# Mamba block with routed experts: a new order of all engines, with two normalisations, the first state and the low rows on other engines

### Which function is being tuned?

```python
def mamba_layer(h, l):                      # two layers, batch 8, 512 tokens, width 256
    u = layernorm(h) * ln_w[l] + ln_b[l]
    z, xBC, dt = split(u @ in_w[l].T, [512, 640, 8])
    dt = softplus(dt + dt_bias[l])
    xBC = silu(causal_conv(xBC, conv_w[l], taps=4) + conv_b[l])
    x, B, C = split(xBC, [512, 64, 64])     # 8 heads of 64, state 64
    state = exp(dt * A) * state + (dt * x) B^T      # scan over the tokens
    y = state C + D * x
    y = y * silu(z)
    y = y * rsqrt(mean(y * y) + eps) * rms_w[l]
    return y @ out_w[l].T + h

x = layernorm(x + mamba(x))
g = x @ gate_w + gate_b                     # 8 experts, the best 2, softmax of the two
x = layernorm(x + sum_over_2(weight * expert(x)))   # expert: silu-gated, 1024 hidden
```

### Which lines change?

The lists of fills are put in a new order. In each `body` the operands of a step are made one piece earlier or used one piece later: the product of B and C stands by itself (`chunk_cb`) and goes ahead of `chunk_b`, the decay scan and the mixing matrix of chunk k+1 go ahead of the second half of chunk k, the transpose of the gated rows (`chunk_c`) goes behind other work, and the output projection of a unit's last chunk (`chunk_d`) moves into the next step. The layer normalisation (`ln_apply`), that of the finished rows (`x1_apply`) and the copy of the first state move from VectorE to ScalarE; the low half of the transposed rows (`u_lows`) moves from VectorE to GpSimd. VectorE now makes the negated means, and GpSimd multiplies them with the reciprocal deviations.

```diff
-PLAIN = ["dt", "c4", "c0", "c1", "c2", "c3", "z0", "z1", "z2", "ln0", "ln1", "z3"]
-WITH3 = ["dt", "c4", "c0", "c1", "c2", "c3", "t0", "t1", "z0", "lg", "z1", "z2", "rk", "ln0", "ln1", "z3"]
+PLAIN = ["dt", "c4", "c0", "c1", "c2", "c3", "z0", "z1", "ln0", "ln1", "z2", "z3"]
+WITH3 = ["dt", "c4", "c0", "c1", "c2", "c3", "z0", "t0", "t1", "z1", "lg", "ln0", "ln1", "z2", "z3", "rk"]
...
 # TensorE, body
-                do_fills(st, ["dt", "c4", "c0"] * s1)
+                do_fills(st, ["dt", "c4"] * s1)
+                chunk_cb(c[1])
+                chunk_b(c[0])
+                if not st.first:
+                    chunk_d(Chunk(st, -1))
+                chunk_a(c[1])
+                do_fills(st, ["c0"] * s1)
                 if s1:
                     steps(st.u + 1, 1 - st.q)
-                chunk_b(c[0])
-                chunk_a(c[1])
+                chunk_z(c[1])
                 chunk_c(c[0])
-                chunk_z(c[1])
                 do_fills(st, ["c1"] * s1)
+                chunk_cb(c[2])
+                chunk_b(c[1])
                 chunk_d(c[0])
+                chunk_a(c[2])
                 do_fills(st, ["c2"] * s1)
...
-                do_fills(st, ["z2"] * s1 + ["rk"] * s3)
-                chunk_b(c[3])
                 if s1:
                     chunk_a(c[4])
+                do_fills(st, ["lg"] * s3 + ["ln0"] * s1)
                 chunk_c(c[3])
-                do_fills(st, ["ln0", "ln1"] * s1)
-                chunk_d(c[3])
-                do_fills(st, ["z3"] * s1)
+                do_fills(st, ["ln1", "z2", "z3"] * s1 + ["rk"] * s3)
...
 # ScalarE
+            def ln_apply(w, wq):
+                e.wait_ge(ln_rs, w + 1)
+                for k in range(NK):
+                    ins = e.activation(hln[:, wq, k, :], hln[:, wq, k, :], ACT.Identity, scale=rs[:, k:k + 1],
+                                       bias=nb[:, k:k + 1])
+                ins.then_inc(ln_done, 1)
+            def x1_apply(st):
...
+                for k in range(NK):
+                    ins = e.activation(x1b[:, wq, k, :], ob[:, wq, k, :], ACT.Identity, scale=rrs[:, k:k + 1],
+                                       bias=rnb[:, k:k + 1])
+                ins.then_inc(x1_ready, 1)
+            def first_state(c):
+                e.wait_ge(z_full, c.u6 + 1)
+                e.activation(state[0:DS, 0].rearrange("p h d -> p (h d)"), pz[0:DS, :], ACT.Copy).then_inc(z_free, 1)
...
 # VectorE, body
                     dt_first(st)
-                if not st.first:
-                    end_b(st)
+                scan(c[1])
+                chunk_mix(c[1])
                 if s1:
                     dt_last(st, ch1)
                     taps(st, "c4", ch1)
                 chunk_b2(c[0])
                 if st.first:
                     low_weights(1, late_w)
+                else:
+                    end_b(st)
                 if s1:
-                    taps(st, "c0", ch1)
                     weigh(st)
-                scan(c[1])
+                chunk_b1(c[1])
                 g_low(c[0])
+                if s1:
+                    taps(st, "c0", ch1)
                 if s3:
                     ch3 = s3_stats(st)
-                chunk_mix(c[1])
-                chunk_b1(c[1])
+                scan(c[2])
+                chunk_mix(c[2])
+                chunk_b2(c[1])
...
-                if s1:
-                    ln_apply(st.u + 2, st.q)
...
-                if s1:
-                    u_lows(st)
...
 # GpSimd
+            def u_lows(w, wq, st, names):
+                for d, name in enumerate(names):
+                    bank, before = st.fill(name)
+                    pool.wait_ge(a_free[bank], before + 1)
+                    pool.tensor_tensor(uT[:, wq, 1, d, :], uf[:, d, :], uT[:, wq, 0, d, :], ALU.subtract
+                                       ).then_inc(ul_ready, 1)
             def rsqrt_ln(w):
                 pool.wait_ge(ln_var, w + 1)
-                pool.tensor_tensor(rs, ve, half_neg[:, :], ALU.pow).then_inc(ln_rs, 1)
+                link(pool.tensor_tensor(rs, ve, half_neg[:, :], ALU.pow), ln_pow, w)
+                pool.tensor_tensor(nb, nm, rs, ALU.mult).then_inc(ln_rs, 1)
...
                 gated(c[3])
                 if not st.last:
                     operands(c[4])
                 scatter_before(st, 6, 8)
+                if not st.last:
+                    u_lows(st.u + 2, st.q, st, ("ln0", "ln1"))
```

More of the change, by code:

```diff
@@ L109, in __init__ @@
         self.epilogue = isinstance(u, int) and u >= MAMBA_UNITS
+        self.before_layer = 0 if isinstance(u, int) and u <= NB else layer
         self.next_layer = 1 if (layer == 1 or (isinstance(u, int) and u == NB - 1)) else 0
@@ L121, in __init__ @@
     def __init__(self, st, k):
-        ahead = 1 if k == NK else 0
-        self.k, self.u = k % NK, st.u + ahead
-        self.q = (st.q + ahead) % 2
+        self.k, self.u = k % NK, st.u + k // NK
+        self.q = (st.q + k // NK) % 2
         self.kq, self.n = k % 2, NK * self.u + self.k
-        self.layer = st.next_layer if ahead else st.layer
-        self.u6, self.st = (NCOUNT_Z * self.u), st
+        self.layer = (st.before_layer, st.layer, st.next_layer)[1 + k // NK]
+        self.u6, self.st, self.own = (NCOUNT_Z * self.u), st, k // NK == 0
     def use(self, kind):
@@ L321, in build @@
         ln_var = sem("ln_var")
+        ln_pow, r_pow = sem("ln_pow"), sem("r_pow")
         ln_rs = sem("ln_rs")
@@ L419, in turned @@
             def turned(v):
-                if v == 0:
-                    return 1, 1
-                return 0, 1 + 6 * v if v <= 10 else 69 + 8 * (v - 11)
+                if v < 2:
+                    names, half, last = FIRST, 0, "ln1" if v == 0 else "ln1n"
+                else:
+                    names = PLAIN if v - 2 <= NB else WITH3
+                    half, last = 7 + 6 * min(v - 2, NB + 1) + 8 * max(v - 3 - NB, 0), "ln1"
+                n = names.index(last)
+                return n % 2, half + n // 2 + 1
             def load_hln(w):
@@ L649, in chunk_a @@
             def chunk_a(c):
-                q, n, k = c.q, c.n, c.k
-                tk = slice(k * P, (k + 1) * P)
+                q, k = c.q, c.k
                 if k == 0:
@@ L656, in chunk_a, with chunk_cb @@
                 for t in range(NCT):
-                    ins = pe.transpose(pt[:, t * P:(t + 1) * P], xcT[:, q, t, tk], ident[:, :])
+                    ins = pe.transpose(pt[:, t * P:(t + 1) * P], xcT[:, q, t, k * P:(k + 1) * P], ident[:, :])
                 ins.then_inc(pt_full, 1)
-                at_least(pe, m_done, n)
+            def chunk_cb(c):
+                q, k = c.q, c.k
+                tk = slice(k * P, (k + 1) * P)
+                if k == 0:
+                    pe.wait_ge(xc_done, 5 * c.u + 1)
+                at_least(pe, m_done, c.n)
                 pe.matmul(CBT, bT[0:DS, q, tk], cT[0:DS, q, tk], start=True, stop=True).then_inc(cb_full, 1)
@@ L744, in body @@
                     turn_b(st.u + 1, 1 - st.q, c[0].n + 1)
-                chunk_b(c[1])
-                chunk_a(c[2])
+                chunk_z(c[2])
                 chunk_c(c[1])
-                chunk_z(c[2])
                 do_fills(st, ["c3"] * s1)
+                chunk_cb(c[3])
+                chunk_b(c[2])
                 chunk_d(c[1])
-                do_fills(st, ["t0", "t1"] * s3 + ["z0"] * s1)
-                chunk_b(c[2])
                 chunk_a(c[3])
+                do_fills(st, ["z0"] * s1 + ["t0"] * s3)
+                chunk_z(c[3])
                 chunk_c(c[2])
-                chunk_z(c[3])
-                do_fills(st, ["lg"] * s3 + ["z1"] * s1)
+                do_fills(st, ["t1"] * s3)
+                do_fills(st, ["z1"] * s1)
+                if s1:
+                    chunk_cb(c[4])
+                chunk_b(c[3])
                 chunk_d(c[2])
-                do_fills(st, ["z2"] * s1 + ["rk"] * s3)
-                chunk_b(c[3])
                 if s1:
                     chunk_a(c[4])
+                do_fills(st, ["lg"] * s3 + ["ln0"] * s1)
                 chunk_c(c[3])
-                do_fills(st, ["ln0", "ln1"] * s1)
-                chunk_d(c[3])
-                do_fills(st, ["z3"] * s1)
+                do_fills(st, ["ln1", "z2", "z3"] * s1 + ["rk"] * s3)
             def prologue(st):
@@ L771, in prologue @@
                 turn_b(0, 0, 0)
+                chunk_cb(Chunk(st, NK))
                 chunk_a(Chunk(st, NK))
@@ L777, in _, with epilogue @@
                 pe.transpose(IDENT4[:, n * P:(n + 1) * P], ident[:, :], ident[:, :])
-            schedule(pe, body, prologue, lambda st: do_fills(st, ONLY3))
+            def epilogue(st):
+                chunk_d(Chunk(st, -1))
+                do_fills(st, ONLY3)
+            schedule(pe, body, prologue, epilogue)
             def part(p, hl, first, n):
@@ L873, in ln_out @@
                 ins.then_inc(a_free[bank], 1)
+            def ln_apply(w, wq):
[5 more added lines that the diff above has]
```

(136 more changed lines are left out.)

11 lines of the change are left out of this document (3 added, 8 removed).

### What does the profiler show before the change?

One profiled execution on the slowest core, in us unless ns is written; L12 is line 12 of the kernel. 1 busy time (PEld: TensorE's weight loads), 2 busy tenths in 40 slices (PEclk: granted clock), 3 DMA queues, 4 the chain that ended last, 5 costly groups with the idle time before them and its releaser, 6 DMA issues.

```text
span 1686.3 us, 39852 instructions
## 1 busy us (share of the span) xinstructions
PE 1354.5 (80%) x13198; PEld 1040.0 (62%) x13199; DVE 1126.9 (67%) x2525; ACT 715.0 (42%) x1610; POOL 772.2 (46%) x667
## 2 busy tenths in 40 slices
PE   2788888888888787887786199999999999983950
PEld 1455555555555455454454189999999999982940
DVE  4888888888887878868876645555555555541546
ACT  2654455555553442443432044444444444430423
POOL 1254555555554455445566452523236050537424
PEclk9999999999999898788887599999999999995985
DMA  4222232332222132122031233313032231143125
GB/s 134 101 64 88 101 112 90 110 100 84 93 95 94 45 107 94 39 91 95 26 134 70 84 129 107 103 34 106 31 103 72 68 103 34 31 139 91 31 63 159
DMA packets 91846, 145.64 MB, mean 86 GB/s; under 512 B 13504, under 2 KB 73664, under 8 KB 91648
## 3 DMA queue, kind: packets, MB, share of 16 engines
q1 hardware_dynamic: 79776, 98.38, 17.9%
q0 software_dynamic: 12000, 46.41, 8.5%
HBM read 103.07 MB, written 41.68 MB: 86 GB/s over the span
## 4 chain that ended last, share of the span: by engine, by line
PE 53%; DVE 18%; issue 14%; POOL 8%; ACT 3%; DMA 1%; SPq 1%; DVEq 1%; POOLq 0%; ACTq 0%
PE pe L819 12%; PE pa L819 11%; PE py L831 11%; DVE arena L1179 4%; PE py L695 3%; DVE arena L1216 3%; PE pa L606 3%; PE pa L598 3%; PE pm L726 2%; POOL arena L1770 2%; ACT arena L871 1%; PE pt L797 1%; POOL arena L1760 1%; DVE arena L1224 1%; PE pz L701 1%
## 5 line engine op out<-in xcount | busy, mean ns | idle before, releaser
L819 PE MATMUL pe<-arena 128*128 128x128 f16 x3456 | 222.6, 221 | 34.1 <-issue 33.9
L819 PEld LDWEIGHTS pe<-arena 128*128 128x128 f16 x3456 | 203.0, 99 | 45.1 <-issue 44.5
L819 PE MATMUL pa<-arena 128*128 128x128 f16 x3456 | 218.2, 220 | 0.4 <-issue 0.4
L831 PE MATMUL py<-arena 128*128 x1728 | 202.1, 273 | 6.3 <-issue 3.9
L1066 ACT ACTIVATE arena<-pe,arena 128x128 f32<-128x128 f32 x576 | 164.3, 372 | 92.4 <-PE pe L819 90.8
L819 PEld LDWEIGHTS pa<-arena 128*128 128x128 f16 x3456 | 200.6, 98 | 0.5 <-issue 0.5
L1179 DVE SCALAR_TENSOR_TENSOR arena<-pa,arena 128x511 f32<-128x511 f32 (+2 forms) x240 | 178.1, 746 | 14.5 <-ACT arena L882 8.5
L831 PEld LDWEIGHTS py<-arena 128*128 128x128 f16 x1728 | 165.7, 98 | 26.2 <-issue 8.3
L1770 POOL TENSOR_TENSOR arena<-arena 128x512 f32<-128x512 f32 x64 | 81.3, 1270 | 197.6 <-DVE arena L1243 197.4
L1554 DVE SCALAR_TENSOR_TENSOR pm<-pa,arena 128x128 f32<-128x128 f32 x288 | 81.7, 352 | 123.6 <-ACT arena L1066 120.9
L726 PE MATMUL pm<-arena 128*128 128x256 f16 x768 | 112.3, 305 | 49.7 <-DVE arena L1152 49.7
(11 more groups left out here) (214 smaller groups left out, 2436.0 us busy)
## 6 DMA issues: line engine op xcount, KB each, us to landing
arena<-step_rows SPq DMA_DIRECT2D x64, 512.0 KB, 4.3
arena<-in_w_exp POOLq DMA_DIRECT2D x32, 768.0 KB, 4.7
arena<-queue SPq DMA_DIRECT2D x75, 128.0 KB, 2.0
answer<-arena SPq DMA_DIRECT2D x72, 128.0 KB, 1.7
arena<-in_x SPq DMA_DIRECT2D x16, 512.0 KB, 5.8
answer<-zeros SPq DMA_DIRECT2D x10, 512.0 KB, 4.7
arena<-h SPq DMA_DIRECT2D x9, 512.0 KB, 5.4
h<-arena SPq DMA_DIRECT2D x8, 512.0 KB, 2.9
```

The lines of the kernel that those rows point to most:

```text
L819: ins = pe.matmul(bank[:, f * P:(f + 1) * P], w_split[:, p, hl, d * 2 * FF + col:d * 2 * FF + col + P], x[:, r, d, :], start=(n == 0), sto ...
L831: ins = pe.matmul(py[:, 0:D], a[:, b, f, :], part(p, hl, W1N + f * D, D), start=(half == 0 and n == 0), stop=(half == 1 and n == len(passe ...
```

### What were the times without the change?

| | us |
|---|---|
| median of 3 runs | 1689.31 (1683.96 to 1692.39) |
| profiled execution | 1688.16, span 1686.3 |
| TensorE busy | 1354.5 (80%) |
| VectorE busy | 1126.9 (67%) |
| GpSimd busy | 772.2 (46%) |
| ScalarE busy | 715.0 (42%) |
| mean granted TensorE clock | 0.911 of full speed |

### Faster or slower?

The edit cost 1.1% of the run time.

The changed kernel took 1710.82 us (median of ten runs, 1703.19 to 1714.38), against 1690.46 us for the kernel before in the same comparison: a ratio of 1.0114, with a 95% interval of 1.0092 to 1.0136. It is 20 us slower; 1622 us had been forecast.

What follows compares the result with a forecast made beforehand. TensorE's 41 us and a few waits were taken to bound each Mamba unit, once VectorE fell to about 37; 32 us less in early units and 36 in later ones, together 68 us, gave 1622 us, range 1575 to 1685.

Steps and rivals of the forecast that it cites:

- 32 us less in the eight early units: Mamba stage, eight early units: 4 us less in each, as normalisations, low rows and a state copy leave VectorE.
- 36 us less in the eight later ones: Mamba stage, eight later units: 4 to 5 us less in each, as VectorE also loses four applications, 3.5 us.
- VectorE falls to 37 us a unit: Mamba units: VectorE, working about 41 us a unit, loses 4.5 us to engines busy about half of the time.
- TensorE's 41 us and a few waits bound the unit: Mamba units: with VectorE at about 37 us, TensorE's 41 us of work and a few waits set the length.
- the gating product and the low half: TensorE's named waits in seven early units, 25.4 and 17.4 us, some 6 us a unit; new order eases both.
- The strongest way to a loss: Unit's edge: low rows queue on GpSimd, first projection starts late; net 48 us more, 1737 us; slower by over 0.5%: 0.10.

### Why was the prediction wrong?

**The main cause of the measured outcome is TensorE's clock.** The forecast was 32 us less in the eight early units and 36 us less in the eight later ones. Measured were 24.0 us more in eight early periods (called layer 0 here: from unit 1 to unit 9, each marked by the transpose of its decay steps on TensorE) and 7.6 us less in the six periods behind. In layer 0 the new order leaves about as much waiting on TensorE as the old one, but in fewer and longer pieces, and behind these the engine often runs at the lower of its two levels. TensorE's idle time stayed (57.5 to 55.4 us), the granted clock went from 0.97 to 0.90, and the same matmuls took 359.8 us in place of 333.7: 26.0 us more, against the 24.0 by which the stretch grew. With two levels, a mean of 0.97 is an estimated 23 us at the lower one (2 x 0.03 x 391.2), and 0.90 some 83 us (2 x 0.10 x 415.2). The difference, 60 us at half speed, can lengthen matmuls by up to 30 us, which fits.

When 14 extra transposes were put into each of the two longest waits of a unit, the clock of that stretch rose to 0.95, the kernel's own matmuls fell to 338.1 us and the stretch to 403.3 us. That is 11.9 of the 24.0 us, so the run shows the clock as the cause of about half of the loss there; for the rest the busy time and the idle time above are what speaks for it. The whole kernel took 1684.86 us in place of 1710.82. But of the 22.7 us between the two profiled executions 10.8 were gained behind layer 0, where the change had lost nothing. The same transposes in the kernel before were not tried.

**That VectorE falls to 37 us a unit, and the unit gets about 4 us shorter with it, failed twice.** First, a unit does not follow VectorE's load. With the moves to ScalarE and GpSimd alone, in the old order, VectorE worked 33.8 us less in the layer-0 stretch, the stretch stayed (390.8 against 391.2 us) and the kernel took 1697.76 us, a ratio of 1.0043: the idle time went to VectorE itself, whose waits for TensorE's two products grew from 25.8 to 66.6 us. A busy share of 86% looked like a limit and was not one. Second, in the new order VectorE did not even fall: 335.8 us in layer 0, against 337.6, or 42 us a unit. The addition of the residual rows (four instructions a unit) took 1115 ns on average in place of 482, because it now runs beside GpSimd's products; that is 18.3 us of the 35.2 that the moved operations took in the kernel before. Put one place earlier, where GpSimd is idle, it took 480 ns again, and the kernel still needed 1715.55 us. Most of the remaining 15 us went to small instructions of VectorE. One of them, the negated mean, is new: it took 6.2 us (1.3 with the moves alone) and stood in the forecast at nothing. Two others, which weigh the decay steps and scale the mean squares, took 13.5 us in place of 6.0. Why the small ones are slower in the new order was not tried.

The Trainium skill, page "SBUF — State Buffer", section "Who interferes with whom", says that a VectorE instruction with two inputs in SBUF, the on-chip memory, contends with a GpSimd instruction that reads it. The trace agrees: a mean of 482 ns beside an idle GpSimd, 1115 ns with GpSimd at work beside most of them.

**That TensorE's 41 us and a few waits bound the unit took busy time as a constant.** It was read in a stretch with the clock at 0.98. In the new order it is 45 us a unit (359.8 / 8, before 333.7 / 8 = 41.7), because busy time counts slow matmuls in full. This is the step that turned the forecast gain into a loss: a term that the forecast held fixed grew by 3.3 us a unit.

**That the new order sets the gating product and the low half, TensorE's two longest waits, one step further from their users was right, and worth nothing.** The waits for the two fell from 49.5 to 6.0 us in layer 0. Instead came 33.5 us of waits for the next chunk's state and for the banks that VectorE's convolution taps hold, 2.6 us each where the old ones had 1.2. The state is late because a scan and a mixing matrix were put ahead of it on VectorE: with these two put back behind it, the wait for the state fell from 50.4 to 6.5 us between 60 and 950 us. That kernel took 1751.75 us, since the waits for the taps' banks grew. What makes the taps late was not tried by itself.

**The strongest way to a loss was named wrongly.** It was the chain through GpSimd at the unit's edge, which would make each unit's first projection late. TensorE waits there for the low rows 1.1 us in all of layer 0. VectorE's wait for that projection did grow, from 6.6 to 25.1 us. But it grew as much with the moves alone, to 28.1 us, and there the stretch did not become longer.

The Trainium skill, page "TensorE: Matmul & The Clock Gate", Part 1, "What's actually happening", describes a gate whose resting state is the slow one and which activity opens. The trace agrees: six equal matmuls took 1.46 us ahead of an idle time of 2.48 us and 2.76 us behind it.

What stays open: with the extra transposes the layer-0 stretch is still 12.1 us longer than before (403.3 against 391.2). Of these 4.3 us are matmuls, some of which are still slow behind a wait, and 7.8 us are waits or time under the extra transposes. Which of the new order's places this comes from was not tried, nor why the later units are 7.6 us shorter in the changed kernel.

### What carries over to other kernels?

Where TensorE and another engine wait for each other, compare orders by TensorE's idle time and its busy time apart: equal idle time in fewer, longer waits can cost more than it saves, and it shows as busy time and in the granted clock. Taking work from an engine that was 86% busy was worth nothing here; look first whether the chain of waits ends in that work. A cheap test for the clock is to give TensorE something to do in the long waits, on a bank that it owns at that point; here that took 26 us off the changed kernel, and left it 0.6% under the kernel before.

### What did the runs show of the hardware?

Extra work made this kernel faster: 224 more transposes in the layer-0 stretch (27.5 us of TensorE) shortened it by 11.9 us. Behind an idle time of 2.48 us TensorE ran at a granted clock of 0.50 for some 6.6 us, and six matmuls that take 1.46 us took 2.76. Shorter idle times were followed by the lower level too: 1.51 us in the kernel before (clock 0.50 from 301.9 to 305.2 us), and 0.79 and 0.52 us close together in the run with the extra transposes (0.51 from 335.0 to 345.4 us). The same addition on VectorE took 2.3 times as long with GpSimd at work on the same memory beside most of its instructions (a mean of 1115 against 482 ns).
